# Splitting the pairs of score products in the TensorE program of a cross-attention stage

**Profiler page.** One profiled execution on the slowest core, in us unless ns is written; L12 is line 12 of the kernel. 1 busy time (PEld: TensorE's weight loads), 2 busy tenths in 40 slices (PEclk: granted clock), 3 DMA queues, 4 the chain that ended last, 5 costly groups with the idle time before them and its releaser, 6 DMA issues. The chain is left out here.

```text
span 3308.5 us, 85600 instructions
## 1 busy us (share of the span) xinstructions
PE 2677.4 (81%) x28352; PEld 2177.7 (66%) x28352; DVE 2140.7 (65%) x5990; ACT 1558.3 (47%) x4541; POOL 1613.8 (49%) x2714
## 2 busy tenths in 40 slices
PE   6999999997667209996999999999997776666695
PEld 4666666665555209985888888888886665555474
DVE  4767667675699706665767767767765555676444
ACT  4666666664655103332444444444444555666242
POOL 2544545444377750007777777777752221222442
PEclk9999999998888559996999999999998898888797
DMA  2000000000011346651111111111100002000123
GB/s 93 22 23 19 25 19 20 24 19 8 24 52 49 134 142 178 172 152 50 38 29 37 36 29 37 35 30 36 36 21 1 2 0 84 15 16 18 48 60 105
DMA packets 156940, 160.15 MB, mean 48 GB/s; under 512 B 22704, under 2 KB 135728, under 8 KB 155952
## 3 DMA queue, kind: packets, MB, share of 16 engines
q1 hardware_dynamic: 85376, 79.95, 8.3%
q0 software_dynamic: 20736, 42.64, 4.4%
q10 hardware_dynamic: 50608, 34.75, 3.3%
HBM read 103.56 MB, written 53.69 MB: 48 GB/s over the span
## 5 line engine op out<-in xcount | busy, mean ns | idle before, releaser
L1937 POOL DMA_INDIRECT y_picked<-f_ys,idy x256 | 246.2, 962 | 308.8 <-POOLq L98 266.4
L1804 ACT ACTIVATE y_prob<-y_ps_s,y_mx 128x514 f32<-128x514 f32 x256 | 176.3, 689 | 410.4 <-DVE y_mx L2012 410.4
L2325 POOL DMA_INDIRECT f_xs<-acc,f_idx x256 | 262.7, 1026 | 131.1 <-issue 80.7
L1097 ACT ACTIVATE x_prob<-x_ps_s,x_mx 128x289 f32<-128x289 f32 x512 | 252.1, 497 | 125.3 <-DVE x_mx L1332 124.3
L1618 PE MATMUL y_ps_o<-y_v,y_pT 128*128 128x64 f32 x2048 | 262.3, 274 | 10.8 <-DVE y_om L2105 8.9
L1618 PEld LDWEIGHTS y_ps_o<-y_v,y_pT 128*128 128x128 f32 x2048 | 246.9, 192 | 29.0 <-ACT y_pT L1812 28.7
L1332 DVE TENSOR_REDUCE x_mx<-x_ps_s 128x2 f32<-128x578 f32 x256 | 192.6, 752 | 80.5 <-PE x_ps_s L899 80.5
L1812 ACT ACTIVATE y_pT<-y_ps_t 128x512 f32<-128x512 f32 x256 | 152.6, 596 | 149.3 <-PE y_ps_t L1604 146.2
L1339 DVE COPY x_pT<-x_ps_t 128x512 f32<-128x512 f32 x256 | 175.5, 685 | 67.7 <-PE x_ps_t L913 63.1
L1887 POOL TENSOR_TENSOR y_ka<-y_ka,y_ka_sin 128x257 f32<-128x257 f32 x128 | 139.2, 1087 | 141.4 <-DVE y_ka_sin L2022 138.4
L2012 DVE TENSOR_REDUCE y_mx<-y_ps_s 128x1 f32<-128x514 f32 x256 | 175.7, 687 | 27.4 <-PE y_ps_s L1590 25.4
(11 more groups left out here) (494 smaller groups left out, 8365.6 us busy)
## 6 DMA issues: line engine op xcount, KB each, us to landing
fe_xg<-f_xs SPq DMA_DIRECT2D x320, 64.0 KB, 2.1
f_ys<-fe_yk ACTq DMA_DIRECT2D x160, 128.0 KB, 2.3
x_ctxT<-ctx_dram SPq DMA_DIRECT2D x32, 514.0 KB, 3.5
y_ctxT<-ctx_dram SPq DMA_DIRECT2D x32, 514.0 KB, 3.5
f_weights<-w_one_dram ACTq DMA_DIRECT2D x1, 10240.0 KB, 29.7
ge_xg<-g_xs SPq DMA_DIRECT2D x72, 66.0 KB, 1.9
f_xs<-acc,f_idx POOLq DMA_INDIRECT x256
y_picked<-f_ys,idy POOLq DMA_INDIRECT x256, 2.5
```

Source lines behind the costliest of these rows:

```text
L1097: ins = act.activation(prob[:, p, g, :], ps_s[:, gg, 0:KEYS], ACT.Exp, bias=mx[:, p, g:g + 1], accum_out=den[:, s, b, gg:gg + 1])
L1804: ins = act.activation(prob[:, p, :, :], ps_s[:, 2 * p:2 * p + 2, 0:M], ACT.Exp, bias=mx[:, p:p + 1], accum_out=den[:, s, b, p:p + 1])
L1937: pool.indirect_dma_start(out=picked[:, t % 2, k * D:(k + 1) * D], out_offset=None, in_=ys, in_offset=bass.IndirectOffsetOnAxis(ap=idy[:, ...
L2325: pool.indirect_dma_start(out=self.xs, out_offset=bass.IndirectOffsetOnAxis(ap=self.idx[:, t, k:k + 1], axis=0), in_=row, in_offset=None). ...
```

**Starting point.**

| | us |
|---|---|
| median of three runs | 3310.36 (3309.34 to 3313.99) |
| the profiled execution | 3310.36 |
| its span in the profile | 3308.5 |
| TensorE matmul busy, whole span | 2677.4 (81%) |
| VectorE / ScalarE / GpSimd busy | 2140.7 / 1558.3 / 1613.8 |
| score products of the stage | first at 1523.6, last at 2514.9 |
| TensorE matmul busy from 2000 to 2200 | 190.82 of 200, granted clock 1.00 |
| VectorE / ScalarE / GpSimd busy there | 141.35 / 84.25 / 146.93 |

**Task.**

```python
q_a, q_t = heads(lin(x, W_qa, b_qa)), heads(lin(x, W_qt, b_qt))
k_a, v_a = heads(lin(h_a, W_ka, b_ka)), heads(lin(h_a, W_va, b_va))
k_t, v_t = heads(lin(h_t, W_kt, b_kt)), heads(lin(h_t, W_vt, b_vt))
q_a, q_t, k_a, k_t = (rope(...) for each)
s_a = einsum('bhtd,bhkd->bhtk', q_a, k_a)
s_t = einsum('bhtd,bhkd->bhtk', q_t, k_t) * sigmoid(gating_factor[e])
w = softmax(concatenate([s_a, s_t], -1) / sqrt(HD))
out = einsum('bhtk,bhkd->bhtd', w, concatenate([v_a, v_t], 2))
```

**Change tried.** In the TensorE program of a tile the second score product of each pair is issued later: no longer right behind the first, but behind the product of the t keys (in the second stretch behind the first `mix` as well). The order of the other instructions, the programs of the other engines, and all waits stay as they were.

```diff
             def tile(t, s, prev=True, nxt=True):
                 n = 1 - s
                 scores(t, s, 0)
-                scores(t, s, 1)
                 pe.wait_ge(S["v"].sem, S["v"].upto(t, 1))
...
                 keys_t(t, s, 1)
 
+                scores(t, s, 1)
                 if prev:
                     mix(t - 1, n, UN - 1)
...
                 scores(t, s, 2)
-                scores(t, s, 3)
                 turn(t, s, 0)
...
                 keys_t(t, s, 2)
                 mix(t, s, 0)
 
+                scores(t, s, 3)
                 mix(t, s, 1)
                 values(t, s, 2)
...
                 scores(t, s, 4)
-                scores(t, s, 5)
                 pe.wait_ge(S["v"].sem, S["v"].upto(t, 3))
...
                 keys_t(t, s, 3)
 
+                scores(t, s, 5)
                 mix(t, s, 3)
...
                 scores(t, s, 6)
-                scores(t, s, 7)
                 pe.wait_ge(S["v"].sem, S["v"].upto(t, 4))
...
                     keys_t(t + 1, n, 0)
 
+                scores(t, s, 7)
                 mix(t, s, 5)
                 if nxt:
                     values(t + 1, n, 0)
```

**Effect.** Change in run time: +0.57%.

| | before | after |
|---|---|---|
| median of six runs, us | 3309.89 (3306.52 to 3313.99) | 3327.39 (3325.69 to 3334.83) |
| the profiled execution's span, us | 3308.5 | 3332.6 |
| TensorE matmul busy | 2677.4 | 2700.9 |
| period of a tile (own queries' product to own queries' product, steady part) | 31.17 | 31.73 to 31.75 |
| TensorE busy, 2000 to 2400 of the span | 381.51 of 400 | 382.05 of 400 |

The change makes the kernel slower: ratio 1.0057, 95% interval 1.0045 to 1.0069, 17.5 us by the medians. Over 32 tiles the longer period is 32 x 0.56 to 0.58 = 18 to 19 us, so the stage holds all of it. TensorE is as busy as before in equal stretches of time; it gets through less in them (2885 matmuls recorded against 2937 from 2000 to 2400).

The account below looks back on a forecast made before the run. TensorE was taken as the bound. Per tile, splits 1.32 plus lost 0.41 less fills 0.56, 0.14 and 0.17 gave 0.86 us, 27.5 us over 32 tiles: 3338 us forecast, range 3308 to 3350.

Parts of the forecast that it names:

- The step that TensorE sets the period: Second cross-attention, 32 tiles: TensorE, 95% busy, sets the period, so all 27.5 us of added time lie on the path.
- The step that moving a product from ahead of the last stretch's wait gains nothing: Last stretch, key product waiting for VectorE's chain: taking a product from before it only widens the wait, 0.41 us lost.
- The step that later odd scores do not delay VectorE: VectorE's unchanged order rotates the kt keys before the odd maximum, so later odd scores cause no delay; no separate size.
- the fills: Waits filled by moved products, per tile: about 0.56 us recovered in the opening stretch, 0.14 third, 0.17 last.
- The price of a split: At each of four score pairs per tile, splitting adds 0.33 us of TensorE time, 1.32 per tile.
- The rival told in the prediction: Splits cost nothing, switching overlaps neighbours' streaming; about 0.3 us back per tile, 3301 us; chance of faster 0.12.

**Why the prediction was right, and where its sum was too large.**

The kernel took 17.5 us more (3309.89 to 3327.39), with 28 us forecast. The range, 3308 to 3350, holds the result; it is wide, and an unchanged time would have lain in it too. A tile has four stretches, each opened by a pair of score products, and the change splits all four pairs.

**The main cause, shown.** The change makes TensorE go from 128-row work to 64-row score products and back eight times per tile instead of four, and each further time costs 0.3 to 0.4 us. A small matmul put ahead of each pair made 3332.28 us; the same matmul inside each pair made 3367.57 us, 35 us more for equal work and with no score product moved behind other work. Per pair that is 0.40 us in two of them. In a third it is only 0.20, as the small matmul ahead stands behind 8-column matmuls there and itself costs 0.37 us instead of 0.17; the fourth is hidden by a wait for VectorE. Moving the second stretch's product alone, where it fills none of the gaps counted, lengthened that stretch by 0.42 us and the kernel by 12 us; about 0.1 of the 0.42 is a wait for ScalarE, told below, and the rest the split. The costs are seen in the rows: a lone product takes 0.64 us to the next matmul instead of 0.53, and a gap of about 0.09 us stands ahead of it. The weight load behind a score product shows a 0.33 us wait with no releaser, 114 times before in the stretch looked at (1600 to 2450 us), and in the changed kernel 106 times ahead of the mixes, where before there was none. The Trainium skill, TensorEngine Tiling (Array Packing), Key Properties, says that changing the tiling mode drains TensorE. The trace agrees in this: a 128-row weight load behind a score product starts together with its matmul (2014.52 for both), and one in a run of 128-row matmuls 0.11 us ahead of it (2012.83 and 2012.94). No run changed the number of rows alone, so whether it is the rows or something else of these products that makes the load wait is not shown.

**The step that TensorE sets the period** held. Each part's effect on a stretch came back in the time of the whole: the four parts, each moved alone, gave -0.33%, +0.34%, +0.13% and +0.45%, in sum 0.59%, and the full change 0.57%.

**The step that moving a product from ahead of the last stretch's wait gains nothing** held. From the own queries' product to the key product it took 6.23 us before and 6.23 with only that product moved away; the wait for VectorE's chain (rotations of the queries, values, sum of rows, maximum, rotation of the keys) grew from 0.7 to 0.9 us at most. With that one move alone the kernel took 3326.13 us, the dearest of the four.

**The step that later odd scores do not delay VectorE** held for the period: the chain from own queries to key product was the same length in all eight kernels (6.18 to 6.25 us), though VectorE waited longer for score products (64.3 us in the stage for the maximum, against 25.4 before).

**The step that was mis-sized is the fills.** The sum took 0.56 us as recovered in the opening stretch, 0.14 in the third and 0.17 in the last, in all 0.87. By the medians over 26 tiles, start to start, the full change recovers 0.67, 0.19 and 0.24, in all 1.10. Most of the difference lies in the opening stretch: from the first of two small turns to the values it was 0.64 us before and is 0.14 now, so 0.50 came back where the prediction read 0.42, since it had allowed 0.22 for the two turns; with the 0.17 ahead of the mix it had 0.59 us there and put only 0.56 into the sum. In the last stretch the way from the mix to the values fell from 1.13 to 0.91 us, 0.22 against 0.17. The opening stretch was forecast at 0.33 - 0.56 = -0.23 us per tile and gave -0.38 in the full change; with that product alone moved the stretch fell by 0.39 us and the kernel took 3301.74 us against 3311.21. The last stretch was forecast at +0.57 and gave +0.47.

**The price of a split** was sized at 0.33 us. What a stretch gained or lost, with the fills added back, gives 0.29 with the first product moved alone, 0.31 with the second (0.42 less the 0.11 of the wait for ScalarE) and 0.34 with the third, where the even product, alone, takes 0.68 us to the key product instead of 0.63; the small matmul gave 0.40.

**A wait that the prediction did not have** stands in the second stretch. With the odd product gone from behind it, the even product is followed at once by the turn of the probabilities, which waits for ScalarE's exponential: with this product alone moved its weight load starts 0.37 us after ScalarE ends, in every tile, and the even product takes 0.74 us instead of 0.63. In the full change it takes 0.66 and 0.71 by turns, and the stretch gave +0.39 against +0.33 forecast.

By stretch, forecast and measured: -0.23 and -0.38; +0.33 and +0.39; +0.19 and +0.14; +0.57 and +0.47, less 0.04 from own queries to the last stretch. The sum is 0.86 forecast and 0.58 measured by stretches (0.56 to 0.58 by the period).

**The rival told in the prediction**, that switching overlaps with the neighbours and the kernel gets 0.3 us per tile back, is out by the two runs with the small matmul.

**What to carry to other kernels.**

Keep matmuls that use part of the rows of the array side by side; splitting one pair of them costs TensorE 0.3 to 0.4 us here. A split pays only where the moved piece fills more idle time than that: about 0.68 us was filled where it paid, 0.19 and 0.24 us where it did not. A reordering in four places is four changes: judged together they cost 0.57%, while one of them alone gains 0.33%. Before moving work out of the way to a wait, ask who ends the wait; if it is another engine's chain, what is taken out comes back as a longer wait. And ask what the moved piece had been covering: a wait that no row shows can come out when it is gone.

**What the runs showed that was not expected.**

The profiled execution of the changed kernel took 7 us more than the median, and a single tile accounts for it. The period there is 39.70 us (own queries at 1865.18 and 1904.88) against 31.7 around it, 8 us more. The stretches of the trace (us, busy time and instructions of TensorE, its weight loads, VectorE, ScalarE and GpSimd, granted clock, DMA share, GB/s):

```profile
1884.00:1886.00 2.00, 2.00 (x14) 1.45 (x12) 1.93 (x5) 1.15 (x4) 1.93 (x5) 1.00 0.15 37
1886.00:1888.00 2.00, 1.29 (x8) 1.30 (x8) 1.37 (x3) 0.00 (x0) 1.88 (x3) 0.73 0.11 29
1888.00:1890.00 2.00, 2.00 (x9) 1.23 (x9) 0.29 (x1) 0.00 (x0) 0.49 (x1) 0.50 0.02 4
...
1902.00:1904.00 2.00, 2.00 (x9) 1.12 (x8) 0.88 (x2) 0.19 (x1) 1.79 (x3) 0.50 0.14 31
1904.00:1906.00 2.00, 2.00 (x19) 2.00 (x19) 0.69 (x1) 0.78 (x2) 0.80 (x3) 1.00 0.01 2
```

The granted clock falls to 0.50, the 1.2 GHz level, for some 17 us and comes back to 2.4 GHz. TensorE had been busy 2.00 of 2.00 us in each of the stretches from 1878 to 1886, and its only wait there, 0.71 us for om, ends at 1886.73, some 0.2 us before the clock falls. Every tile has a wait of that kind (0.28 us as a rule, and the key product's of 0.9 us is longer than this one), and the other tiles kept the clock, so what brought it on is open. It is not what makes the change slower: the periods of 31.75 us are from stretches at clock 1.00.
